# An early-fusion transformer layer: the row scales of an FFN tile behind its first rounding operations

## The chip, the cores and the metric

One core of one Trainium2 chip runs the whole program. The metric is the device time of one execution in microseconds. The kernel before took 1864.21 us (median of 3 runs, 1861.16 to 1866.62).

## What is computed

Sixteen images become 256 tokens each (a Sobel gradient size, summed over three channels), 512 text tokens are put behind them, and one transformer layer follows: attention with a single head over 768 tokens of width 256, and a gated FFN whose activations and weights are rounded to FP4 in blocks of 16.

```python
def fp4_quant_dequant(x):
    xb = x.reshape(shape[:-1] + (shape[-1] // BLOCK, BLOCK))
    scale = jnp.max(jnp.abs(xb), axis=-1, keepdims=True) / 6.0
    scale = jnp.maximum(scale, jnp.float32(1e-12))
    xn = xb / scale
    idx = jnp.searchsorted(_MID, jnp.abs(xn))
    q = _GRID[idx] * jnp.sign(xn) * scale
    return q.reshape(shape)

gate = fp4_linear(x, w_gate)          # 256 -> 704
y = fp4_linear(x, w_up)
h = jax.nn.silu(gate) * y
return fp4_linear(h, w_down)          # 704 -> 256, its input h rounded too
```

The change touches the rounding of the hidden activations `h`, 128 tokens x 704, with 44 blocks in a row.

## The kernel before

**Tiles and slots.** A batch has 768 tokens, 6 tiles of 128, taken in 3 pairs. The work is a software pipeline over 48 pairs: slot J does attention of pair J (`att`), the second normalisation and first rounding of pair J-1 (`prev`), gate and up products of pair J-3 (`ffn`), and the end of the FFN of pair J-4 (`old`), with preparation of pair J+3 and J+4. j = J mod 3. Each engine runs its own list of `slot` calls; what stands in a slot is in order by hand, and semaphores are the only ties between engines. From J = 6 on 36 slots run as 6 turns of a loop of 6 slots, and the last slots are written out.

**The path of an FFN tile.** TensorE's `gate_up(t, a)` gives half a (352 columns) of tile t. ScalarE applies silu (L471), VectorE multiplies with the up half (`gate`, L979; its end lets TensorE start the next half). `hidden_max` (L828) takes the largest of each block, `hidden_scales` makes the block scales (L834, L836) and the inverse (L992), which releases GpSimd's `ffn_arg_of` (L348: `gated` times inverse scales, into `ffn_v`). VectorE then rounds in five steps: `upper_half` (L843, waits for `ffn_arg`), `exponent` (L847), `rounding_constant` (L852), `add_constant` (L856) and `grid_value` (L860), which releases `ffn_value_of` on GpSimd: two products, one with `ffn_s_hi`, one with `ffn_s[.., 4]`, which TensorE turns and multiplies with the down weights. `finish` (L1016) scales the result by `down_s`.

**The row scales.** The block scales are split into a bf16 part and a remainder after division by the largest of the row. `row_scales` (L995 to L1007) does it in five VectorE instructions: maximum (L999), inverse (L1001), `down_s` (L1002), `ffn_s_hi` (L1004) and the remainder (L1006). It needs the block scales of L836 alone. Its results are read by GpSimd's two products behind L860 and by `finish`.

**Where things stand in VectorE's slot.** Tile 1 of pair J-4 opens the slot: gate(1,1), `hidden_scales`, `row_max(0)` (L966), `row_scales`, L843, L847, L852, `residual` (L973), L856, L860, `row_max(1)`. Tile 0 of pair J-3 closes it: gate(0,1), `hidden_scales`, `row_scales`, an image operation (L1169 at j = 1, L1176 at j = 2), gate(1,0), L843, L847, `finish` (L1016), L852, L856, L860, L973.

**GpSimd's order.** Behind `ffn_arg_of` of tile 0 comes, for images still to be done, one operation on 128 x 1536 numbers: L415 (j = 0), L417 (j = 1) or L424 (j = 2). Behind `ffn_arg_of` of tile 1 at j = 1 come L377 and L380 (128 x 512). At the other j nothing comes before `ffn_value_of`. The same rounding steps run for the pair of the `prev` stage, with `pair_v` and `pair_r`.

Of the kernel before, what the change touches and what calls it, by code (L numbers as in the profile page):

```python
# [63 lines left out]
def early_fusion_kernel(nc, x, txt, Wq, Wk, Wv, Wo, w_gate, w_up, w_down, out):  # L64
# [3 lines left out]
    with ExitStack() as ctx:  # L68
# [159 lines left out]
        def there(J, off, n=N):  # L228

            return not isinstance(J, int) or 0 <= J + off < n  # L230
# [580 lines left out]
        def _(dve):  # L811
            step = [0, 0, 0]

            def tick(ins):

                ins.then_inc(vec_step, 1)
                step[1] += 1
                return step_now()

            def step_now():  # L820
                return step[0] + step[1]

            def settle(mark=None):

                dve.wait_ge(vec_step, step_now() if mark is None else mark)

            def block_max(src, s):
                return tick(nc.vector.tensor_reduce(s, src.rearrange("p (n k) -> p n k", k=BLK), AX.X, ALU.max,  # L828
                                                    apply_absolute_value=True))

            def block_scales(s, mark):

                settle(mark)
                down = tick(nc.vector.tensor_scalar(s[:, 2], s[:, 0], TIE_DOWN / GRID_MAX, SCALE_MIN, ALU.mult,  # L834
                                                    ALU.max))
                tick(nc.vector.tensor_scalar(s[:, 1], s[:, 0], 1.0 / GRID_MAX, SCALE_MIN, ALU.mult, ALU.max))  # L836
                return down


            def upper_half(v, r):  # L840

                upper = v.bitcast(U16).rearrange("p (n two) -> p n two", two=2)[:, :, 1]
                return tick(nc.vector.tensor_scalar(r[:, 0].bitcast(U16), upper, 1, None, ALU.bitwise_or))  # L843

            def exponent(r, mark):
                settle(mark)
                return tick(nc.vector.tensor_scalar(r[:, 1].bitcast(U16), r[:, 0].bitcast(U16), EXP_HI, None,  # L847
                                                    ALU.bitwise_and))

            def rounding_constant(r, mark):  # L850
                settle(mark)
                return tick(nc.vector.tensor_scalar(r[:, 1], r[:, 1], 1.0, MAGIC, ALU.max, ALU.mult))  # L852

            def add_constant(r, mark):
                settle(mark)
                return tick(nc.vector.tensor_tensor(r[:, 0], r[:, 0], r[:, 1], ALU.add))  # L856

            def grid_value(r, mark, into=2):
                settle(mark)
                return nc.vector.tensor_tensor(r[:, into], r[:, 0], r[:, 1], ALU.subtract)  # L860
# [97 lines left out]
            def slot(J, b, j, par):  # L958
                att, prev, ffn, old = there(J, 0), there(J, -1), there(J, -3), there(J, -4)

                def row_max(t):

                    dve.wait_ge(energy_ready, 2 * J + t + 1)
                    if prev:
                        dve.wait_ge(prob_turned, 2 * (J - 1) + t + 1)
                    nc.vector.tensor_scalar(prob[:, t, :], energy_flat, neg_qk[:, 0:1], None, ALU.mult, ALU.min,  # L966
                                            accum_out=negmax[:, t:t + 1]).then_inc(max_ready, 1)

                def residual(a, t, bank):

                    q, ab = (j, par) if a is J else ((j - 1) % PAIRS, par if j else 1 - par)
                    dve.wait_ge(attended, 2 * a + t + 1)
                    nc.vector.scalar_tensor_tensor(h1[:, ab, 2 * q + t, :], rows[:, bank, 0:D], rinv[:, t:t + 1],  # L973
                                                   h[:, ab, 2 * q + t, :], ALU.mult, ALU.add).then_inc(attn_taken, 1)

                def gate(f, t, a):
                    dve.wait_ge(silu_ready, 4 * f + 2 * t + a + 1)
                    g = gated[:, t, a * HALF:(a + 1) * HALF]
                    nc.vector.scalar_tensor_tensor(g, gu[:, 1, 0:HALF], w_size[:, 3, 0:1], g, ALU.mult, ALU.mult)\  # L979
                        .then_inc(gated_ready, 1)  # L980

                def hidden_max(f, t):
                    dve.wait_ge(gated_ready, 4 * f + 2 * t + 2)
                    return block_max(gated[:, t], ffn_s[:, t, 0])

                def hidden_scales(f, t, mark):

                    s = ffn_s[:, t]
                    down = block_scales(s, mark)
                    plain = step_now()  # L990
                    settle(down)
                    nc.vector.reciprocal(s[:, 3], s[:, 2]).then_inc(ffn_scaled, 1)  # L992
                    return plain

                def row_scales(t, mark):  # L995

                    s = ffn_s[:, t]
                    settle(mark)
                    largest = tick(nc.vector.tensor_reduce(row_s[:, t, 0:1], s[:, 1], AX.X, ALU.max))  # L999
                    settle(largest)  # L1000
                    inverse = tick(nc.vector.reciprocal(row_s[:, t, 1:2], row_s[:, t, 0:1]))  # L1001
                    tick(nc.vector.tensor_tensor(down_s[:, t:t + 1], row_s[:, t, 0:1], w_size[:, 4, 0:1], ALU.mult))  # L1002
                    settle(inverse)
                    high = tick(nc.vector.tensor_scalar(ffn_s_hi[:, t], s[:, 1], row_s[:, t, 1:2], None, ALU.mult))  # L1004
                    settle(high)
                    tick(nc.vector.scalar_tensor_tensor(s[:, 4], s[:, 1], row_s[:, t, 1:2], ffn_s_hi[:, t],  # L1006
                                                        ALU.mult, ALU.subtract))  # L1007

                def finish(f, t, bank):

                    q = (j - 4) % PAIRS
                    bf, fp = batch_of(b, j, -4)
                    dve.wait_ge(down_ready, 2 * f + t + 1)
                    if t == 0 and there(J, -7):
                        dve.wait_ge(out_stored[q], 16 * bf)
                    nc.vector.scalar_tensor_tensor(res[:, q, t, :], rows[:, bank, 0:D], down_s[:, t:t + 1],  # L1016
                                                   h1[:, (par + fp) % 2, 2 * q + t, :], ALU.mult, ALU.add)\
                        .then_inc(down_taken, 1)
# [18 lines left out]

                if old:
                    gate(J - 4, 1, 1)
                    mark = hidden_scales(J - 4, 1, hidden_max(J - 4, 1))  # L1040
                if att:
                    row_max(0)
                if old:
                    row_scales(1, mark)
                if ffn and not att:
                    gate(J - 3, 0, 0)

                if old:
                    dve.wait_ge(ffn_arg, 2 * (J - 4) + 2)
                    dve.wait_ge(ffn_quantised, 4 * (J - 4) + 2)  # L1050
                    mark = upper_half(ffn_v[:, 1], ffn_r)
                    mark = exponent(ffn_r, mark)
                    mark = rounding_constant(ffn_r, mark)
                if prev:
                    residual(J - 1, 1, 1)
                if old:
                    mark = add_constant(ffn_r, mark)
                if old:
# [23 lines left out]
                if prev:  # L1082
                    dve.wait_ge(ln2_rstd, J - 1 + 1)
                    for t in range(2):
                        mark = tick(nc.vector.tensor_scalar(pair_x[:, t * D:(t + 1) * D], h1[:, pp, 2 * pq + t, :],
                                                            mean2[:, t:t + 1], rstd2[:, t:t + 1],
                                                            ALU.subtract, ALU.mult))
                if prev:
                    settle(mark)
                    mark = block_max(pair_x[:], pair_s[:, 0])  # L1090
# [50 lines left out]
                if prev:  # L1141
                    dve.wait_ge(pair_arg, J - 1 + 1)
                    mark = upper_half(pair_v[:], pair_r)
                if prev:
                    mark = exponent(pair_r, mark)
# [5 lines left out]
                if prev:  # L1151
                    mark = rounding_constant(pair_r, mark)
                    mark = add_constant(pair_r, mark)
# [7 lines left out]
                    normalise(1)  # L1161
                if ffn:
                    gate(J - 3, 0, 1)
                    mark = hidden_scales(J - 3, 0, hidden_max(J - 3, 0))
                    row_scales(0, mark)

                if j == 1 and has_batch(b + 2):
                    dve.wait_ge(vsum_ready, b + 2 + 1)
# [9 lines left out]
                if ffn:  # L1178
# [4 lines left out]
                    mark = upper_half(ffn_v[:, 0], ffn_r)  # L1183
                    mark = exponent(ffn_r, mark)
                if old:
                    finish(J - 4, 1, 1)
                if ffn:
                    mark = rounding_constant(ffn_r, mark)
                    mark = add_constant(ffn_r, mark)
                    grid_value(ffn_r, mark).then_inc(ffn_rounded, 1)  # L1190
# [5 lines left out]
            def around(turn_no):  # L1196
# [6 lines left out]
                step[1] = 0  # L1203

            run(dve, slot, weight, around)


# [24 lines left out]
```

## Time and profile before

| | before |
|---|---|
| runs, median (lowest to highest) | 1864.21 us (1861.16 to 1866.62) |
| span of the profiled execution | 1867.3 us |
| VectorE busy | 1631.2 us, 87%, 3871 instructions |
| TensorE busy (matmuls) | 1416.8 us, 76% |
| GpSimd busy | 885.5 us, 47%, 608 instructions |
| ScalarE busy | 847.1 us, 45% |
| DMA queue of the kernel's transfers | 7.9% of 16 engines |
| mean granted TensorE clock | 0.895 |

A timeline row gives the start (us from the span's start), the length in us, the engine (DVE is VectorE, ACT ScalarE, POOL GpSimd, PE TensorE), the line of the kernel, the operation, and what is written and read. In square brackets stands the idle time of the engine before it and what ended it. A row's length counts from issue to end, so an instruction that is held by something the profile doesn't name as a wait looks long.

### The profile page before, as it was taken

How to read it: one execution, taken by the hardware profiler on the slowest of the kernel's cores; microseconds unless marked ns; L12 is line 12 of the kernel's file. 1: busy time of each engine (PE TensorE's matmuls, PEld its weight loads, DVE VectorE, ACT ScalarE, POOL GpSimd, SP SyncE). 2: the span in 40 equal slices, each digit the busy share in tenths (PEclk: the TensorE clock that was granted, in tenths of full speed). 3: DMA queues.
4: the chain of work that ended last, by engine and by line, in shares of the span. 5: the costliest groups of instructions: out<-in, count | busy, mean ns of one | idle time of the engine just before them, and what ended most of it. 6: DMA issues, size and time to landing. Idle time of an engine off the chain costs nothing.

```text
span 1867.3 us, 30718 instructions
## 1 busy us (share of the span) xinstructions
PE 1416.8 (76%) x10450; PEld 1023.6 (55%) x10450; DVE 1631.2 (87%) x3871; ACT 847.1 (45%) x1095; POOL 885.5 (47%) x608
## 2 busy tenths in 40 slices
PE   1236577788778788878778787878778887889975
PEld 1114355556556566556556565556556655667653
DVE  0675779999999999999999999899999999998876
ACT  0214254545536364545536354545536454555421
POOL 1443534554545554454544555455554545454433
PEclk6557789989999999989989999989999899999998
DMA  2010010101001010101001010101001010000000
GB/s 83 34 51 25 6 38 14 38 20 37 21 19 46 12 43 21 37 22 36 22 19 46 12 42 22 37 21 36 24 18 47 12 40 24 12 12 13 6 12 17
DMA packets 33093, 51.35 MB, mean 28 GB/s; under 512 B 1670, under 2 KB 16294, under 8 KB 32934
## 3 DMA queue, kind: packets, MB, share of 16 engines
q1 hardware_dynamic: 32934, 49.26, 7.9%
q8 instruction: 97, 1.59, 0.4%
q14 instruction: 62, 0.51, 0.1%
HBM read 36.67 MB, written 12.58 MB: 26 GB/s over the span
## 4 chain that ended last, share of the span: by engine, by line
DVE 48%; issue 25%; PE 16%; ACT 4%; POOL 4%; DMA 2%; DVEq 1%; SPq 0%; POOLq 0%; ACTq 0%
DVE ffn_s_hi L1004 8%; PE gu L542 6%; PE energy L542 5%; DVE gated L979 4%; DVE ffn_s L828 4%; PE rows L542 4%; DVE prob L966 2%; DMA img<-in_x_dram 2%; DVE stats L1120 2%; DVE xn L1030 2%; DVE yT L865 2%; POOL rstd L386 2%; DVE stats L1069 1%; DVE ffn_r L856 1%; DVE ffn_r L843 1%
## 5 line engine op out<-in xcount | busy, mean ns | idle before, releaser
L542 PE MATMUL gu<-gT,xqT 128*128 128x352 f16 x1152 | 229.6, 341 | 218.7 <-DVE gated L979 218.1
L471 ACT ACTIVATE gated<-gu,w_size 128x352 f32<-128x352 f32 x192 | 106.3, 554 | 526.8 <-PE gu L542 522.7
L348 POOL TENSOR_TENSOR ffn_v<-ffn_r,ffn_s_hi 128x704 f16<-128x704 bf16 x96 | 131.9, 1374 | 363.2 <-DVE ffn_r L860 363.2
L542 PEld LDWEIGHTS gu<-gT,xqT 128*128 128x128 f16 x1152 | 110.3, 103 | 293.9 <-DVE gated L979 236.4
L542 PE MATMUL energy<-xnT,yT 128*128 128x512 f16 (+1 forms) x1152 | 233.1, 358 | 14.6 <-issue 7.3
L542 PE MATMUL gu<-uT,xqT 128*128 128x352 f16 x1152 | 241.8, 354 | 0.0
L542 PE MATMUL rows<-vo,probT 128*128 128x256 f16 x1728 | 217.5, 283 | 9.3 <-DVE vo L865 9.3
L542 PE MATMUL rows<-dT,hqT 128*128 128x256 f16 x1728 | 208.1, 276 | 17.1 <-DVE yT L865 12.3
L542 PEld LDWEIGHTS rows<-vo,probT 128*128 128x128 f16 x1728 | 176.4, 102 | 43.9 <-DVE vo L865 10.7
L542 PEld LDWEIGHTS rows<-dT,hqT 128*128 128x128 f16 x1728 | 168.8, 99 | 47.7 <-DVE yT L865 19.2
L458 ACT CAST probT<-turn 128x768 f16<-128x768 f32 x192 | 152.9, 796 | 81.9 <-PE turn L552 75.7
L348 POOL TENSOR_TENSOR ffn_v<-gated,ffn_s 128x704 f32<-128x704 f32 x96 | 133.2, 1387 | 114.4 <-DVE ffn_s L992 114.4
L542 PEld LDWEIGHTS energy<-xnT,yT 128*128 128x128 f16 x1152 | 119.2, 106 | 121.1 <-issue 43.2
L542 PEld LDWEIGHTS gu<-uT,xqT 128*128 128x128 f16 x1152 | 125.7, 109 | 81.0
L463 ACT ACTIVATE prob<-prob,negmax 128x768 f32<-128x768 f32 x96 | 89.6, 934 | 153.4 <-DVE prob L966 153.1
L1004 DVE TENSOR_SCALAR ffn_s_hi<-ffn_s,row_s 128x44 bf16<-128x44 f32 x96 | 159.2, 1658 | 0.0
L458 ACT COPY hqT<-turn 128x1536 f16<-128x1536 f16 x96 | 137.5, 1432 | 43.9 <-PE turn L678 42.4
L979 DVE SCALAR_TENSOR_TENSOR gated<-gu,w_size,gated 128x352 f32<-128x352 f32 x192 | 111.1, 579 | 51.5 <-ACT gated L471 39.6
L348 POOL TENSOR_TENSOR ffn_v<-ffn_r,ffn_s 128x704 f16<-128x704 bf16 x96 | 133.3, 1388 | 0.0
L966 DVE TENSOR_SCALAR_CACHE_REDUCE prob<-energy,neg_qk 128x768 f32<-128x768 f32 x96 | 93.6, 975 | 23.4 <-PE energy L542 23.3
L348 POOL TENSOR_TENSOR pair_v<-pair_r,pair_s 128x512 f32<-128x512 bf16 x48 | 55.2, 1150 | 114.9 <-DVE pair_r L860 114.9
L678 PE MATMUL turn<-ident,ffn_v 128*128 128x128 f16 x1152 | 81.9, 220 | 31.6 <-DVE xnT L865 21.6
(138 smaller groups left out, 2996.5 us busy)
## 6 DMA issues: line engine op xcount, KB each, us to landing
img<-in_x_dram SPq DMA_DIRECT2D x16, 768.0 KB
out_dram<-res SPq DMA_DIRECT2D x48, 256.0 KB, 2.1
img<-in_x_dram SPq DMA_DIRECT2D x32, 381.0 KB
h<-in_txt_dram SPq DMA_DIRECT2D x32, 256.0 KB, 2.7
w_in<-in_L_ffn_w_gate_dram SPq DMA_DIRECT2D x1, 704.0 KB
w_in<-in_L_ffn_w_up_dram SPq DMA_DIRECT2D x1, 704.0 KB
w_in<-in_L_ffn_w_down_dram SPq DMA_DIRECT2D x1, 704.0 KB
w_in<-in_L_attn_Wq_dram SPq DMA_DIRECT2D x1, 256.0 KB, 2.8
```

Of the source, the lines that this page charges most:

```text
L348: return nc.gpsimd.tensor_tensor(o.rearrange("p (n k) -> p n k", k=BLK), a.rearrange("p (n k) -> p n k", k=BLK), s.unsqueeze(2).broadcast_ ...
L386: nc.gpsimd.tensor_tensor(rstd2[:], var2[:, 3], half_pow[:], ALU.pow).then_inc(ln2_rstd, 1)
L458: nc.scalar.copy(dst, src).then_inc(done, 1)
L463: nc.scalar.activation(prob[:, t, :], prob[:, t, :], ACT.Exp, bias=negmax[:, t:t + 1], scale=-1.0, accum_out=rowsum[:, t:t + 1]).then_inc( ...
L471: nc.scalar.activation(gated[:, t, a * HALF:(a + 1) * HALF], gu[:, 0, 0:HALF], ACT.Silu, scale=w_size[:, 2, 0:1]).then_inc(silu_ready, 1)
L542: return nc.tensor.matmul(o, l, r, start=first, stop=last)
L678: last = nc.tensor.matmul(turn16[:, q, c * P:(c + 1) * P], hq[:, t, q, at:at + P], ident16[:], start=c == 0, stop=True, is_transpose=True, ...
L828: return tick(nc.vector.tensor_reduce(s, src.rearrange("p (n k) -> p n k", k=BLK), AX.X, ALU.max, apply_absolute_value=True))
L865: nc.vector.tensor_tensor(dst, src, hi, ALU.subtract).then_inc(done, 1)
L966: nc.vector.tensor_scalar(prob[:, t, :], energy_flat, neg_qk[:, 0:1], None, ALU.mult, ALU.min, accum_out=negmax[:, t:t + 1]).then_inc(max_ ...
L979: nc.vector.scalar_tensor_tensor(g, gu[:, 1, 0:HALF], w_size[:, 3, 0:1], g, ALU.mult, ALU.mult)\
L1004: high = tick(nc.vector.tensor_scalar(ffn_s_hi[:, t], s[:, 1], row_s[:, t, 1:2], None, ALU.mult))
```

## The change

`row_scales` is called at other places of VectorE's list. For tile 1 it moves from behind `row_max(0)`, ahead of L843, to behind L852 and `residual`, ahead of L856. For tile 0 it moves from directly behind `hidden_scales` to behind L843, L847 and `finish(J - 4, 1, 1)`, ahead of L852. The mark on which it waits is kept in a variable of its own, `plain`. No instruction is added or taken away.

```diff
@@ -1037,11 +1037,9 @@
 
                 if old:
                     gate(J - 4, 1, 1)
-                    mark = hidden_scales(J - 4, 1, hidden_max(J - 4, 1))
+                    plain = hidden_scales(J - 4, 1, hidden_max(J - 4, 1))
                 if att:
                     row_max(0)
-                if old:
-                    row_scales(1, mark)
                 if ffn and not att:
                     gate(J - 3, 0, 0)
 
@@ -1053,6 +1051,8 @@
                     mark = rounding_constant(ffn_r, mark)
                 if prev:
                     residual(J - 1, 1, 1)
+                if old:
+                    row_scales(1, plain)
                 if old:
                     mark = add_constant(ffn_r, mark)
                 if old:
@@ -1161,8 +1161,7 @@
                     normalise(1)
                 if ffn:
                     gate(J - 3, 0, 1)
-                    mark = hidden_scales(J - 3, 0, hidden_max(J - 3, 0))
-                    row_scales(0, mark)
+                    plain = hidden_scales(J - 3, 0, hidden_max(J - 3, 0))
 
                 if j == 1 and has_batch(b + 2):
                     dve.wait_ge(vsum_ready, b + 2 + 1)
@@ -1185,6 +1184,7 @@
                 if old:
                     finish(J - 4, 1, 1)
                 if ffn:
+                    row_scales(0, plain)
                     mark = rounding_constant(ffn_r, mark)
                     mark = add_constant(ffn_r, mark)
                     grid_value(ffn_r, mark).then_inc(ffn_rounded, 1)
```

## Rows read from the trace of the kernel before

**Rows 1.** The page: its head, and busy time by engine.

```profile
span 1867.3 us, 30718 instructions
...
PE 1416.8 (76%) x10450; PEld 1023.6 (55%) x10450; DVE 1631.2 (87%) x3871; ACT 847.1 (45%) x1095; POOL 885.5 (47%) x608
```

**Rows 2.** Groups of VectorE's instructions by form: total us, mean ns, idle before.

```profile
L1004 DVE TENSOR_SCALAR ffn_s_hi<-ffn_s,row_s 128x44 bf16<-128x44 f32 x96 | 159.2, 1658 | 0.0
...
L1002 DVE TENSOR_TENSOR down_s<-row_s,w_size 128x1 f32<-128x1 f32 x96 | 84.9, 885 | 0.0
```

**Rows 3.** Timeline (start us, length us), row scales with GpSimd idle, loop's turn.

```profile
981.58 1.02 DVE L966 TENSOR_SCALAR_CACHE_REDUCE prob<-energy,neg_qk 128x768 f32<-128x768 f32 x1 [0.93 <-PE energy L542]
...
982.52 0.20 DVE L999 TENSOR_REDUCE row_s<-ffn_s 128x1 f32<-128x44 f32 x1
...
982.95 0.25 DVE L1004 TENSOR_SCALAR ffn_s_hi<-ffn_s,row_s 128x44 bf16<-128x44 f32 x1
...
983.43 0.53 DVE L843 TENSOR_SCALAR ffn_r<-ffn_v 128x704 uint16<-128x704 uint16 x1
```

**Rows 4.** Timeline, tile 1 at j = 2: GpSimd's product, row scales, L843.

```profile
944.98 1.39 POOL L348 TENSOR_TENSOR ffn_v<-gated,ffn_s 128x704 f32<-128x704 f32 x1 [0.58 <-DVE ffn_s L992]
...
945.66 0.19 DVE L999 TENSOR_REDUCE row_s<-ffn_s 128x1 f32<-128x44 f32 x1
...
946.75 0.52 DVE L843 TENSOR_SCALAR ffn_r<-ffn_v 128x704 uint16<-128x704 uint16 x1
```

**Rows 5.** Timeline, tile 1 at j = 1: GpSimd's image addition, L843, L847.

```profile
908.97 1.27 POOL L380 TENSOR_TENSOR grad<-grad 128x512 f32<-128x512 f32 x1
...
910.23 0.52 DVE L843 TENSOR_SCALAR ffn_r<-ffn_v 128x704 uint16<-128x704 uint16 x1
...
910.78 0.34 DVE L847 TENSOR_SCALAR ffn_r<-ffn_r 128x704 uint16<-128x704 uint16 x1
```

**Rows 6.** Timeline, start-up: VectorE and GpSimd instructions that meet.

```profile
194.01 2.61 DVE L1169 SCALAR_TENSOR_TENSOR smooth<-img,vsum 128x1536 f32<-128x1536 f32 x1
194.96 4.93 POOL L417 TENSOR_TENSOR vdiff<-img 128x1536 f32<-128x1536 f32 x1
...
222.08 2.58 POOL L348 TENSOR_TENSOR w_in<-stage,wscale 128x1408 f32<-128x1408 bf16 x1 [2.46 <-DVE stage L860]
...
222.52 2.42 DVE L843 TENSOR_SCALAR pair_r<-pair_v 128x512 uint16<-128x512 uint16 x1
```

**Rows 7.** Timeline: L843 and L402 on the pair's rounding.

```profile
923.48 0.42 DVE L843 TENSOR_SCALAR pair_r<-pair_v 128x512 uint16<-128x512 uint16 x1
...
923.70 3.48 POOL L402 TENSOR_TENSOR vsum<-img 128x1536 f32<-128x1536 f32 x1
```

**Rows 8.** Timeline, tile 0 at j = 0: L415 on GpSimd, L843.

```profile
1003.08 3.42 POOL L415 TENSOR_TENSOR grad<-grad 128x1536 f32<-128x1536 f32 x1
...
1007.26 0.52 DVE L843 TENSOR_SCALAR ffn_r<-ffn_v 128x704 uint16<-128x704 uint16 x1
```

**Rows 9.** Timeline, tile 0 at j = 1: L417 on GpSimd, L843.

```profile
933.10 3.43 POOL L417 TENSOR_TENSOR vdiff<-img 128x1536 f32<-128x1536 f32 x1
...
938.94 0.52 DVE L843 TENSOR_SCALAR ffn_r<-ffn_v 128x704 uint16<-128x704 uint16 x1
```

**Rows 10.** Timeline, tile 0 at j = 2: L424 on GpSimd, L843.

```profile
967.93 2.75 POOL L424 TENSOR_TENSOR grad<-smooth 128x1536 f32<-128x1536 f32 x1
...
973.09 0.52 DVE L843 TENSOR_SCALAR ffn_r<-ffn_v 128x704 uint16<-128x704 uint16 x1
```

**Rows 11.** List of VectorE's waits: us in total, times, longest.

```profile
DVE gated L979 <- ACT gated L471: 39.6, 40, 6.6
```

**Rows 12.** Timeline: L834 of tile 1, and a wait of gate(1,1).

```profile
943.89 0.55 DVE L834 TENSOR_SCALAR ffn_s<-ffn_s 128x44 f32<-128x44 f32 x1
...
1084.45 0.58 DVE L979 SCALAR_TENSOR_TENSOR gated<-gu,w_size,gated 128x352 f32<-128x352 f32 x1 [1.30 <-ACT gated L471]
```

**Rows 13.** Timeline, tail: gate(1,0) waits for ScalarE.

```profile
1721.33 0.58 DVE L979 SCALAR_TENSOR_TENSOR gated<-gu,w_size,gated 128x352 f32<-128x352 f32 x1 [0.61 <-ACT gated L471]
```

## The prediction

> **What bounds the kernel.** Read first the page's busy shares: VectorE 87%, TensorE 76%, the others below half; from 300 to 1680 us VectorE has next to no idle time, so a microsecond more or less in its queue is a microsecond of the kernel, unless a wait swallows it [rows 1]. Then the groups of its instructions. Writing 44 numbers per partition at L1004 lasts 1,658 ns on average and multiplying a single number at L1002 885 ns [rows 2]. Neither works that long. Third, the timeline around one tile with VectorE and GpSimd side by side. With GpSimd idle the five instructions of the row scales need 0.91 us together, from the start of L999 (982.52) to that of L843 (983.43) [rows 3]. With GpSimd at work L1002 and L1004 end when GpSimd's instruction ends. They wait for something the two engines share; reductions, reciprocals and everything with a PSUM operand (L966, L979, L1016, L973) keep their length beside GpSimd. So the busy time of L1004 is mostly waiting in disguise, and the question is whether what takes its place in the queue has to wait for the same GpSimd instruction.
>
> **Tile 1, ordinary (26 in the steady part, 4 in the tail).** The order is hidden scales, L966, row scales, L843. Before, the row scales begin at 945.66 and L843 at 946.75, 1.09 us behind; GpSimd's product (ffn_arg), on which L843 waits, ends at 944.98 + 1.39 = 946.37 [rows 4]. So 0.73 of the 1.09 us lay under a wait that L843 has anyway. After: L843 starts at about 946.40, the 0.03 being what such a wait takes to be noticed (an estimate: VectorE's instructions follow their releasers within some hundredths in these rows). It gains 0.35. The row scales now stand behind L973, where GpSimd waits for L860 and nothing hides them: they cost the 0.91 us of [rows 3]. Everything queued behind them (L856, L860, the GpSimd products that wait for L860, row_max(1)) is late by 0.91 - 0.35 = **+0.56 us**. 26 x 0.56 = +14.6 us.
>
> **Tile 1 with image work behind the product (j = 1, 14 tiles).** GpSimd runs L377 and then L380, from 908.97 to 910.24; now L1004 is held by the one and L1006 by the other, and L843 starts at 910.23, L847 ends at 911.12 [rows 5]. After: L843 stands at that place. Does GpSimd hold it too? One row says so: at 222.52 the same operation of the pair took 2.42 us and ended at 224.94, 0.28 behind GpSimd's 224.66 [rows 6]. Free it takes 0.42 [rows 7], so being held hides 0.14 of it, and the 0.52 us form ends 0.38 behind its releaser. L377 ends just before 908.97, so L843 ends at about 909.3; L380 is held for it (ends about 910.4), L847 ends 0.34 - 0.14 = 0.20 behind, about 910.6. Gain 0.53, cost 0.91: +0.38 us, x 14 = +5.3 us.
>
> **Tile 0 (40 tiles with a long image operation behind the product).** At j = 0, L415 runs to 1006.50. Before: held through it, then L1006, L979, and L843 from 1007.26 to 1007.78. After: L979 runs beside GpSimd as soon as ScalarE's half is there, L843 is held and ends at 1006.50 + 0.38 = 1006.88. Gain 0.90, cost 0.91: +0.01, x 14 = +0.1 us [rows 8]. At j = 1 the image operation L1169 of VectorE (two SBUF inputs) moves ahead in time, and it and GpSimd exclude each other: at 194.01 they met, and L417 took 4.93 instead of 3.43 us [rows 6, 9]. So L417 ends 1.50 later, at 938.03, and L843 at 938.41 instead of 939.46: gain 1.05, cost 0.91, -0.14 us. At j = 2 L1176 against L424 gives 970.68 + 1.50 + 0.38 = 972.56 for 973.61, again -0.14 [rows 10]. 26 x -0.14 = -3.6 us. So the removed stall of 1.3 to 3.5 us at L1004 returns at L843: GpSimd's queue, not L1004, sets when rounding can go on.
>
> The Trainium skill has a rule for the one row on which this rests. SBUF — State Buffer, section "Who interferes with whom": a tensor_scalar in a two-port mode, or a VectorE operation with two SBUF inputs, takes the port pair shared with GpSimd for its whole length, and whoever issues first holds the other up. By it L843 (tensor_scalar, SBUF to SBUF) is held, as in the row at 222.52; were it not, the sum would be that of the second rival.
>
> **What comes back.** gate(1,0) (L979) no longer stands behind the row scales; it can run up to 4 us earlier, so gate_up(1,1) on TensorE and the last silu do too. ScalarE's silu makes VectorE wait 39.6 us in 40 places [rows 11]; about 17 us in 20 places of the list of waits lie in the steady part, the two longest (6 us each) at the very end and are untouched. Where gate(1,1) waits under about 0.9 us nothing comes back, since L834 behind it is then held by GpSimd's second product anyway (0.55 for 0.18 us at 943.89). Ten waits of 1.0 to 1.4 us, such as 1.30 at 1084.45, give some 0.5 each [rows 12]: -5.2 us. Three waits of L966 for TensorE at the loop's turn (0.93 at 981.58) and one of 0.3 vanish as TensorE runs ahead [rows 3]: -3.2 us.
>
> **Tail (8 pairs without image work).** Tile 0: gate(1,0) waits for ScalarE, 0.61 us at 1721.33, whatever stands before it, so the row scales were free and now cost the whole 0.91 in 6 tiles; the other two give +0.1 and +0.6 [rows 13]: +6.2 us. Tile 1: four or five at 0.56, the rest near 0: +3.0. Later waits on ScalarE swallow perhaps 2 (estimate). +7.2 us. The first 262 us have no FFN tile.
>
> **Sum:** 14.6 + 5.3 + 0.1 - 3.6 - 5.2 - 3.2 + 7.2 = **+15.2 us**. The profiled span is 1867.3 us (0.2% over the runs' median), after it would be 1882.5; on the median, 1864.2 + 15.2 = **1879.4 us**. No DMA is moved, and SP, ScalarE and TensorE keep their order. Bounds: the 0.91 is measured with nothing beside it, so little room; the tile 0 term lies between -0.21 (VectorE first at the port) and +0.01 each; the returns between nothing (+8.4) and all 17 us (-11.8).
>
> **Rivals.** (1) *Nothing comes back*, and the tail swallows nothing: 15.2 + 8.4 + 2 = +25.6, 1889.8 us. For it: a silu that is early finds VectorE late. Against: VectorE's waits are real idle time. (2) *L843 is not held* and runs beside GpSimd; only L847 waits. For it: most pair rows show 0.42 us with a GpSimd record beside it, as 923.48 with L402 from 923.70; against: there L843 began first, and the row at 222.52 [rows 6, 7]. L847 would end 0.20 behind GpSimd: tile 0 gives 1.44 - 0.91 at j = 0 and 1.60 - 0.91 otherwise, tile 1 at j = 1 1.08 - 0.91. In place of 0.1 - 3.6 + 5.3 stand -7.4 - 17.9 - 2.4: -14.3 in all, 1849.9 us, *faster*. It decides as soon as L843 passes GpSimd in tile 0. (3) *All of ScalarE's waits return*: +15.2 - 11.8 = +3.4, 1867.6 us, within 0.3%. (4) *The held time simply vanishes*, as the group list suggests: 96 x (1.66 - 0.25) = 135 us at L1004 alone, 1729 us [rows 2, 3]; against it, L843 needs the same GpSimd instruction to end. (5) *The row scales are held at their new place too*, so that the change does not do what it says; against it, GpSimd has then nothing to run but what waits for L860.
>
> **How the numbers follow.** A measurement here tells 0.3% (5.6 us) from no change. Forecast 0.64 (of which 0.04 falls within 0.3%), rival 1 0.12, rival 2 0.12, rival 3 0.10, rival 4 and 5 0.02 in all, counted as faster. Slower: 0.60 + 0.12 = 0.72; same 0.04 + 0.10 = 0.14; faster 0.14. Range: from rival 3 and a little under it to rival 1, 1863 to 1890 us, which leaves out rivals 2 and 4.
>
> **What the profile would show.** L1004 at 0.25 us everywhere, L1002 and L1006 at 0.3 or less; ffn_r L843 at 3 to 5 us in tile 0 of the steady part and about 1.7 in tile 1 at j = 1 (L847 then 1.3); L417 or the product before it lengthened by L1169; gate_up waiting far less for gated; L992 to the end of L860 0.56 us longer in plain tile 1, 0 to 0.14 shorter in tile 0. I am wrong if ffn_r L843 stays at 0.52 us in tile 0, or if VectorE's waits grow elsewhere.

## The result, and the profile after

| | before | after |
|---|---|---|
| median of the runs | 1865.4 us (6 runs, 1861.2 to 1869.8) | 1875.9 us (6 runs, 1872.4 to 1879.6) |
| ratio | | 1.0058, 95% interval 1.0038 to 1.0077 |
| span of the profiled execution | 1867.3 us | 1873.0 us |

The change makes the kernel slower by 0.6%, 10.5 us by the medians. The page of the changed kernel, its head and the busy shares, beside [rows 1]:

```profile
span 1873.0 us, 30718 instructions
...
PE 1414.8 (76%) x10450; PEld 1019.6 (54%) x10450; DVE 1580.5 (84%) x3871; ACT 846.2 (45%) x1095; POOL 922.8 (49%) x608
```

VectorE's busy time fell by 51 us and the kernel got slower: most of what left was time in which an instruction was held, and it came back in part as another hold and in part as a named wait. VectorE's groups by form in the changed kernel (total us, mean ns, idle before), beside [rows 2]:

```profile
L843 DVE TENSOR_SCALAR ffn_r<-ffn_v 128x704 uint16<-128x704 uint16 x96 | 179.2, 1867 | 37.9 <-POOL ffn_v L348 37.8
...
L847 DVE TENSOR_SCALAR ffn_r<-ffn_r 128x704 uint16<-128x704 uint16 x96 | 46.3, 482 | 3.3
L1006 DVE SCALAR_TENSOR_TENSOR ffn_s<-ffn_s,row_s,ffn_s_hi 128x44 f32<-128x44 f32 x96 | 25.4, 265 | 3.4
L1004 DVE TENSOR_SCALAR ffn_s_hi<-ffn_s,row_s 128x44 bf16<-128x44 f32 x96 | 23.7, 246 | 0.0
...
L1002 DVE TENSOR_TENSOR down_s<-row_s,w_size 128x1 f32<-128x1 f32 x96 | 13.5, 140 | 0.0
```

L1004 lost 135.5 us and L1002 71.4; L843 gained 129.5 busy (it took 0.52 us each before, as in [rows 8 to 10]) and 37.8 of waiting for GpSimd's product.

**Tile 1, ordinary.** The timeline of the changed kernel at the tile of [rows 4] (start us, length us):

```profile
943.40 1.39 POOL L348 TENSOR_TENSOR ffn_v<-gated,ffn_s 128x704 f32<-128x704 f32 x1 [0.58 <-DVE ffn_s L992]
944.08 0.08 DVE L966 DVE_READ_ACCUMULATOR prob<-energy,neg_qk 128x1 f32 x1
...
944.81 0.53 DVE L843 TENSOR_SCALAR ffn_r<-ffn_v 128x704 uint16<-128x704 uint16 x1 [0.65 <-POOL ffn_v L348]
...
946.41 0.19 DVE L999 TENSOR_REDUCE row_s<-ffn_s 128x1 f32<-128x44 f32 x1
...
947.29 0.52 DVE L856 TENSOR_TENSOR ffn_r<-ffn_r 128x704 bf16<-128x704 bf16 x1
```

L843 starts 0.73 us behind the start of L966's last part (944.08), where before it started 1.09 behind it (945.66, the moment at which L999 began), and 0.02 after the product's end. So it comes 0.36 us earlier. The row scales take 0.88 us at their new place (946.41 to 947.29), with nothing beside them. Net +0.54 us from L992 to the end of L860.

**Tile 1 at j = 1**, the changed kernel beside [rows 5], and **tile 0 at j = 0**, beside [rows 8]:

```profile
1012.58 1.27 POOL L377 TENSOR_TENSOR grad<-grad 128x512 f32<-128x512 f32 x1
1012.66 1.57 DVE L843 TENSOR_SCALAR ffn_r<-ffn_v 128x704 uint16<-128x704 uint16 x1 [0.66 <-POOL ffn_v L348]
1013.93 1.43 POOL L380 TENSOR_TENSOR grad<-grad 128x512 f32<-128x512 f32 x1
1014.26 1.29 DVE L847 TENSOR_SCALAR ffn_r<-ffn_r 128x704 uint16<-128x704 uint16 x1
```

```profile
1001.01 3.43 POOL L415 TENSOR_TENSOR grad<-grad 128x1536 f32<-128x1536 f32 x1
1001.11 0.58 DVE L979 SCALAR_TENSOR_TENSOR gated<-gu,w_size,gated 128x352 f32<-128x352 f32 x1 [1.52 <-ACT gated L471]
1001.61 3.22 DVE L843 TENSOR_SCALAR ffn_r<-ffn_v 128x704 uint16<-128x704 uint16 x1
1004.86 0.34 DVE L847 TENSOR_SCALAR ffn_r<-ffn_r 128x704 uint16<-128x704 uint16 x1
```

Two holds take turns in the first: L843 is held by L377 and ends 0.38 behind it (1014.23 for 1013.85); L380 is held by L843 (1.43 for 1.27 us); L847 is held by L380 and ends 0.19 behind it. In the second L843 is held through L415 and ends 0.39 behind it (1004.83 for 1004.44).

**Tile 0 at j = 1**, beside [rows 9]; L1168 is L1169 of the kernel before:

```profile
930.28 1.70 DVE L1168 SCALAR_TENSOR_TENSOR smooth<-img,vsum 128x1536 f32<-128x1536 f32 x1
930.45 2.77 POOL L348 TENSOR_TENSOR ffn_v<-gated,ffn_s 128x704 f32<-128x704 f32 x1 [1.27 <-DVE ffn_s L992]
...
932.72 0.58 DVE L979 SCALAR_TENSOR_TENSOR gated<-gu,w_size,gated 128x352 f32<-128x352 f32 x1 [0.74 <-ACT gated L471]
...
933.18 3.43 POOL L417 TENSOR_TENSOR vdiff<-img 128x1536 f32<-128x1536 f32 x1
933.25 3.74 DVE L843 TENSOR_SCALAR ffn_r<-ffn_v 128x704 uint16<-128x704 uint16 x1
```

VectorE is first at the port: L1168 runs at once, the product takes 2.77 instead of 1.39 us, L417 follows with its own 3.43, and L843 is held by it to 936.99.

**Waits.** VectorE's and TensorE's lists in the changed kernel (us in total, times, longest), beside [rows 11]:

```profile
DVE gated L979 <- ACT gated L471: 66.1, 49, 6.6
...
DVE ffn_r L843 <- POOL ffn_v L348: 37.8, 54, 1.5
```

```profile
PE gu L542 <- DVE gated L979: 108.6, 44, 3.7
```

and TensorE's in the kernel before:

```profile
PE gu L542 <- DVE gated L979: 218.1, 80, 4.0
```

TensorE waits half as long for the gate: in the timelines gate(1,0) stands 3.6 us nearer to L992 at j = 0 and j = 2 and 4.4 at j = 1. ScalarE's waits grew in sum, but they now stand ahead of gate(1,0) in tile 0, where VectorE would be held anyway; ahead of gate(1,1) only loop turns and the tail have any.

**Where the 10.5 us are.** Stretches from L992 to the end of L860 of a tile, and from there to the next L992, summed over the two timelines and subtracted:

| piece | forecast | traces |
|---|---|---|
| tile 1, 26 plain tiles, with TensorE's waits at the loop's turn | +14.6 - 3.2 | +11.3 us |
| tile 1, 14 tiles at j = 1 | +5.3 | +5.8 |
| tile 0, 14 tiles at j = 0 | +0.1 | 0.0 |
| tile 0, 26 tiles at j = 1 and 2 | -3.6 | -7.3 |
| between L860 of tile 0 and the next tile (ScalarE's waits) | -5.2 | -6.1 |
| between L860 of tile 1 and the next tile | 0 | -1.7 |
| tail | +7.2 | +7.0 |
| sum | +15.2 | +9.1 |
| start-up, before the first FFN tile | 0 | -3.4 |

(The rows are rounded one by one.) The start-up contains none of the moved instructions. The first L992 came at 262.8 us in the profile before and between 258 and 264 in those of the changed kernel and of the six kernels below that keep GpSimd's work whole, in no order of speed: it is the spread of single executions, and why the two spans differ by 5.7 us only. The +9.1 of the rest is what the change does, and the medians' +10.5 (interval 7.1 to 14.4) agrees.

### The profile page after: what moved, and what is told of

It is laid out like the page before. It is cut to its first block, busy times and chain, and to the rows that moved or that the text cites. A ratio compares the mean times of both kernels' runs of the same rounds, so it can differ in the third digit from the quotient of the medians.

```text
span 1873.0 us, 30718 instructions
## 1 busy us (share of the span) xinstructions
PE 1414.8 (76%) x10450; PEld 1019.6 (54%) x10450; DVE 1580.5 (84%) x3871; ACT 846.2 (45%) x1095; POOL 922.8 (49%) x608
## 4 chain that ended last, share of the span: by engine, by line
DVE 44%; issue 24%; POOL 16%; PE 10%; DMA 2%; ACT 2%; DVEq 1%; POOLq 0%; SPq 0%; ACTq 0%
POOL ffn_v L348 8%; DVE ffn_r L843 7%; PE gu L542 5%; PE rows L542 2%; POOL grad L415 2%; DVE ffn_r L856 2%; DMA img<-in_x_dram 2%; DVE gated L979 2%; DVE prob L966 2%; DVE h L973 2%; DVE ffn_r L847 2%; DVE ffn_s L828 2%; POOL rstd L386 2%; DVE stats L1069 2%; POOL pair_v L348 2%
## 5 line engine op out<-in xcount | busy, mean ns | idle before, releaser
L542 PE MATMUL gu<-gT,xqT 128*128 128x352 f16 x1152 | 222.1, 333 | 108.8 <-DVE gated L979 108.6
L348 POOL TENSOR_TENSOR ffn_v<-ffn_r,ffn_s_hi 128x704 f16<-128x704 bf16 x96 | 131.7, 1372 | 341.7 <-DVE ffn_r L860 341.7
L542 PE MATMUL energy<-xnT,yT 128*128 128x512 f16 (+1 forms) x1152 | 245.7, 372 | 52.0 <-DVE prob L966 41.3
L348 POOL TENSOR_TENSOR ffn_v<-gated,ffn_s 128x704 f32<-128x704 f32 x96 | 169.0, 1760 | 108.2 <-DVE ffn_s L992 108.2
L542 PE MATMUL rows<-vo,probT 128*128 128x256 f16 x1728 | 211.0, 278 | 12.3 <-DVE vo L865 10.0
L542 PE MATMUL gu<-uT,xqT 128*128 128x352 f16 x1152 | 219.6, 330 | 0.0
L843 DVE TENSOR_SCALAR ffn_r<-ffn_v 128x704 uint16<-128x704 uint16 x96 | 179.2, 1867 | 37.9 <-POOL ffn_v L348 37.8
L542 PEld LDWEIGHTS rows<-vo,probT 128*128 128x128 f16 x1728 | 172.1, 100 | 44.8 <-DVE vo L865 11.7
L979 DVE SCALAR_TENSOR_TENSOR gated<-gu,w_size,gated 128x352 f32<-128x352 f32 x192 | 111.2, 579 | 76.9 <-ACT gated L471 66.1
L678 PE MATMUL turn<-ident,ffn_v 128*128 128x128 f16 x1152 | 91.0, 224 | 109.9 <-POOL ffn_v L348 84.5
L542 PEld LDWEIGHTS gu<-uT,xqT 128*128 128x128 f16 x1152 | 119.6, 104 | 71.6
L678 PEld LDWEIGHTS turn<-ident,ffn_v 128*128 128x128 f16 x1152 | 69.0, 99 | 141.9 <-issue 57.1
L348 POOL TENSOR_TENSOR ffn_v<-ffn_r,ffn_s 128x704 f16<-128x704 bf16 x96 | 132.9, 1384 | 0.0
L348 POOL TENSOR_TENSOR pair_v<-pair_r,pair_s 128x512 f32<-128x512 bf16 x48 | 55.1, 1148 | 114.9 <-DVE pair_r L860 114.9
```

The costliest lines, as they stand in the source:

```text
L348: return nc.gpsimd.tensor_tensor(o.rearrange("p (n k) -> p n k", k=BLK), a.rearrange("p (n k) -> p n k", k=BLK), s.unsqueeze(2).broadcast_ ...
L542: return nc.tensor.matmul(o, l, r, start=first, stop=last)
L678: last = nc.tensor.matmul(turn16[:, q, c * P:(c + 1) * P], hq[:, t, q, at:at + P], ident16[:], start=c == 0, stop=True, is_transpose=True, ...
```

## The experiments

### One tile alone

Tile 1 alone moved, tile 0 as before (`t1_only`), and the reverse (`t0_only`):

```diff
 # t1_only, against the changed kernel
-                    plain = hidden_scales(J - 3, 0, hidden_max(J - 3, 0))
+                    mark = hidden_scales(J - 3, 0, hidden_max(J - 3, 0))
+                    row_scales(0, mark)
...
-                    row_scales(0, plain)
 # t0_only, against the kernel before
-                    mark = hidden_scales(J - 3, 0, hidden_max(J - 3, 0))
-                    row_scales(0, mark)
+                    plain = hidden_scales(J - 3, 0, hidden_max(J - 3, 0))
...
+                    row_scales(0, plain)
                     mark = rounding_constant(ffn_r, mark)
```

> The row scales move in tile 1 alone; tile 0 stays as before. Theory (each tile pays 0.91 us at the new place and gets back only what the wait for GpSimd's product had not covered): +0.55 us in 26 plain tiles, +0.4 in 14 at j = 1, +2 to 3 in the tail, and nothing comes back from ScalarE's waits, as gate(1,0) stands where it stood: +20 us against before, slower than the full change. Rival (the loss comes from tile 0, where VectorE's image operation now meets GpSimd's product at the port): within 3 us of before.

> The row scales move in tile 0 alone; tile 1 stays as before. Theory: -0.28 us in 26 tiles, 0 in 14, about -6 from ScalarE's waits that vanish and -3 from TensorE's at the loop's turn, +5 to 6 in the tail: -8 to -12 us against before, faster than both kernels. Rival (the loss comes from tile 0): +10 us, as the full change.

`t1_only` took 1883.5 us against 1864.9: ratio 1.0111 (1.0091 to 1.0132), +20.7 us by the ratio. `t0_only` took 1851.7: ratio 0.9940 (0.9922 to 0.9958), -11.2 us. So the change is a loss in tile 1 and a gain in tile 0, and the rival that put the loss into tile 0's meeting at the port is out. By tile the two traces repeat the table: in `t1_only` +0.55 and +0.39 us (medians), in `t0_only` 0.01 and twice -0.28. One part was wrong: tile 1 alone costs next to nothing in the tail (+0.3 us in that trace, expected 2 to 3).

Whether the two parts add up to the whole is less clear. By the ratios they give +9.5 us, with some 4 us of interval on each; by the medians +5.4; and between the traces, start-up apart, 15.5 - 11.0 = +4.5, where the whole change gives +9.1. One piece of that gap can be named: the 2.7 us at the loop's turn come back in `t1_only` and in `t0_only` alike, but in the whole change only once. Most of the rest lies in the tail.

### The row scales of tile 1 twice

```diff
                     row_scales(1, plain)
+                    row_scales(1, plain)
```

> The changed kernel with the row scales of tile 1 computed twice at the new place (five more instructions in 48 tiles, the same values written again). Theory: nothing hides them there, 0.91 us each in the 40 tiles of the steady part: +36 us against the changed kernel, about +46 us against before; every tile 1 longer by 0.9 us from L992 to the end of L860. Rival (VectorE has slack at that place, the row scales are free and the loss has another cause): within 5 us of the changed kernel.

1919.7 us against 1861.9 of before, ratio 1.0309 (1.0285 to 1.0332); against the changed kernel, by the two ratios, +47 us. In the 40 tiles of the steady part the trace shows 34.8 us, 0.87 each, and 10 more in the tail, which the expectation had left out. In VectorE's timeline the second pass begins 0.89 us behind the first:

```profile
1072.90 0.19 DVE L999 TENSOR_REDUCE row_s<-ffn_s 128x1 f32<-128x44 f32 x1
...
1073.79 0.19 DVE L999 TENSOR_REDUCE row_s<-ffn_s 128x1 f32<-128x44 f32 x1
...
1074.67 0.52 DVE L856 TENSOR_TENSOR ffn_r<-ffn_r 128x704 bf16<-128x704 bf16 x1
```

VectorE has no slack at this place: 0.9 us more of its work is 0.9 us more of the kernel.

### GpSimd's long image operations cut

```diff
-  nc.gpsimd.tensor_tensor(grad[:, 0], grad[:, 0], grad[:, 1], ALU.add)
+  nc.gpsimd.tensor_tensor(grad[:, 0, :, :, 0:8], grad[:, 0, :, :, 0:8], grad[:, 1, :, :, 0:8], ALU.add)
```

and in the same way for L417 and L424; the first image is kept whole (the diff shows the cut alone). The kernel leaves out most of the image tokens from the second image on.

> The changed kernel, with GpSimd's three long image operations L415, L417 and L424 cut to 8 columns of 256 from the second image on, so that the image tokens are not computed. Theory (it is these operations that hold L843 through the port): ffn_r L843 falls from a mean of 1.87 us to below 0.7, tile 0 gets shorter by 2.5 to 3.2 us from L992 to the end of L860, -100 to -110 us against the changed kernel, -90 to -100 against before. Rival (L843 is slow at its new place for another reason, for instance because it follows a reciprocal or waits for GpSimd's semaphore late): L843 keeps its length and the time falls by less than 20 us.

> The kernel before with the same three operations cut. Theory: L1004 falls from 1.66 to about 0.4 us, tile 0 gets shorter by 2.5 to 3.2 us, -105 to -120 us against before. With the hold gone from both kernels the change costs 0.4 to 0.5 us more at j = 0 in tile 0 than it did, so that it is slower by 15 to 25 us here instead of 10. Rival (the change is bad only because L843 takes over the hold): without the hold it makes no difference.

The changed kernel so cut took 1752.1 us, ratio to before 0.9406 (0.9391 to 0.9422); the kernel before so cut 1730.4, ratio 0.9283 (0.9264 to 0.9303). ffn_r L843 (L847 in this file), first with the change and then without it:

```profile
L847 DVE TENSOR_SCALAR ffn_r<-ffn_v 128x704 uint16<-128x704 uint16 x96 | 66.2, 690 | 37.3 <-POOL ffn_v L348 37.1
```

```profile
L847 DVE TENSOR_SCALAR ffn_r<-ffn_v 128x704 uint16<-128x704 uint16 x96 | 49.7, 517 | 0.0
...
L1008 DVE TENSOR_SCALAR ffn_s_hi<-ffn_s,row_s 128x44 bf16<-128x44 f32 x96 | 42.1, 438 | 0.0
```

L843 fell from 1.87 to 0.69 us and, in the other kernel, L1004 (L1008 there) from 1.66 to 0.44, and neither instruction was touched. So both were held by the same operations, and the hold passed from the one to the other. The gain was larger than expected in both (-122 us by the two ratios and -133.5); part of it is a start-up 5 to 9 us shorter. The trace agrees with the expected 2.5 to 3.2 us in tile 0 (3.15, 3.14 and 2.46).

Without the hold the change costs 21.7 us by the medians (1752.1 - 1730.4). That was expected, but not for its stated reason: tile 0 at j = 0 costs 0.00 and not 0.4 to 0.5. Between the two traces tile 1 costs 19.9 us (17.1 in the whole change), 2.4 come back between tiles (7.8) and 4.6 in tile 0 (7.3), and the tail costs 6.1. So the larger loss is mostly of returns that fail: with the operations cut, VectorE waits only 24.4 us in 22 places for ScalarE even without the change, and there is little to give back.

### The part that needs no port left at the old place

`row_scales` cut in two: the maximum and the inverse stay early, down_s, ffn_s_hi and the remainder go to the new place; in tile 0 alone (`split_t0`, tile 1 as before) and in both.

```diff
                     plain = hidden_scales(J - 3, 0, hidden_max(J - 3, 0))
+                    inverse = row_first(0, plain)      # L999, L1001
...
-                    row_scales(0, plain)
+                    row_rest(0, inverse)               # L1002, L1004, L1006
```

> Tile 1 as before. In tile 0 the maximum (L999) and the inverse (L1001) stay directly behind hidden_scales, where VectorE waits for GpSimd's product anyway, and only down_s, ffn_s_hi and the remainder stand ahead of L852. Theory: the two need no port and are free there, 0.31 us of the 0.91 in 48 tiles: 13 to 15 us below the run with tile 0 moved whole, about -24 us against before. Rival (VectorE isn't what limits any more once tile 0 is repaired, TensorE is): no more than 3 us below that run.

> Both tiles moved as in the change, but the maximum and the inverse stay early in both: directly behind hidden_scales in tile 0, behind row_max(0) in tile 1. Theory: 0.31 us in 48 + 44 tiles less than the full change, about -28 us from it, -17 us against before; and 7 us slower than with tile 1 as before, since the late part (0.60 us) costs 0.25 more in tile 1 than the 0.35 it cost there. Rival (TensorE limits): as the run with only tile 0 split.

1844.7 us, ratio 0.9911 (0.9891 to 0.9931), and 1842.4 us, ratio 0.9892 (0.9874 to 0.9910): both beat both kernels. Against `t0_only`, `split_t0` gained 5.4 us by the ratios (7.0 by the medians) where 13 to 15 were expected. Between the two traces it gained 12.3, start-up apart: 0.36 us per tile at j = 0 but 0.23 at j = 1 and 2, 11 us in the steady part. The two ratios' intervals leave some 5 us either way, and why the runs show less than the traces stays open. The timeline at j = 1 shows why a tile gains less there than at j = 0 (L1012 and L1014 are L999 and L1001, L1185 is L1169):

```profile
1022.11 0.14 DVE L1012 TENSOR_REDUCE row_s<-ffn_s 128x1 f32<-128x44 f32 x1
1022.27 1.39 POOL L348 TENSOR_TENSOR ffn_v<-gated,ffn_s 128x704 f32<-128x704 f32 x1 [1.26 <-DVE ffn_s L992]
1022.28 0.17 DVE L1014 RECIPROCAL row_s<-row_s 128x1 f32<-128x1 f32 x1
1022.39 2.88 DVE L1185 SCALAR_TENSOR_TENSOR smooth<-img,vsum 128x1536 f32<-128x1536 f32 x1
...
1023.61 4.95 POOL L417 TENSOR_TENSOR vdiff<-img 128x1536 f32<-128x1536 f32 x1
```

The two early instructions let GpSimd go first. L1185 is held by the product, L417 by L1185, and L417 ends 6.80 us behind the start of L992 (1021.76) instead of 6.67 in the changed kernel (936.61 for 929.94). Who is first at the port is worth 0.13 us a tile.

`split_both` was expected 7 us behind `split_t0` and is level with it. In its steady part it is 3.5 us behind, mostly 0.18 in a plain tile 1 where theory had 0.25, but the tail gives 3.3 back. The 0.07 between the two is a wrong size of the late part: it takes 0.53 us and not 0.60, since L1004 no longer waits for the inverse and starts 0.07 us behind L1002 instead of 0.12. The same 0.05 or so is why tile 0 gained 0.36 at j = 0 and not 0.31. That the two differ at all isn't shown by the runs. The rival, TensorE as the new limit, had `split_t0` within 3 us of `t0_only`; the tiles of the trace speak against it.

### down_s behind L860

From `split_both`, L1002 moved out of `row_rest` to behind `grid_value` in both tiles (and a wait for it in the last slots).

```diff
                     grid_value(ffn_r, mark).then_inc(ffn_rounded, 1)
+                    row_down(0)                        # L1002
```

> As the run with both tiles split, but down_s (L1002), which only the final scaling reads, is computed behind L860 in both tiles. Theory: 0.12 us leave the part on which L860 waits; in tile 0 nothing is paid behind it, since L834 of the next tile is held by GpSimd's second product there anyway (0.99 for 0.18 us in the changed kernel). So 0.12 us x 40 in tile 0, about nothing in tile 1: -4 to -6 us against the run with both tiles split, about -25 against before. Rival (L1002 is itself held by the product that starts at L860's end, 1.3 us each, as it was in the kernel before): +50 us or more.

1839.6 us, ratio 0.9871 (0.9850 to 0.9893). The rival is out: in the list of groups the instruction (L1025 here) takes 152 ns, since it starts ahead of GpSimd's product.

```profile
L1025 DVE TENSOR_TENSOR down_s<-row_s,w_size 128x1 f32<-128x1 f32 x96 | 14.6, 152 | 0.0
```

A tile of either kind is shorter by 0.06 to 0.07 us, not 0.12, and seven of the fourteen of tile 1 at j = 1 are longer by 0.20. The timelines of `split_both` and then of this kernel show why it isn't 0.12 (L1020 and L1019 are L1004):

```profile
1029.35 0.15 DVE L1019 TENSOR_TENSOR down_s<-row_s,w_size 128x1 f32<-128x1 f32 x1
1029.42 0.24 DVE L1020 TENSOR_SCALAR ffn_s_hi<-ffn_s,row_s 128x44 bf16<-128x44 f32 x1
```

```profile
1030.34 0.24 DVE L1019 TENSOR_SCALAR ffn_s_hi<-ffn_s,row_s 128x44 bf16<-128x44 f32 x1
```

In `split_both` down_s kept L1004 back by 0.07 us only, and with down_s gone L1004 starts where down_s had stood (0.39 and 0.40 us behind the start of `finish`). The 0.12 had been read where L1004 still waited for the inverse. In the steady part the traces of the two differ by 0.5 us, as 3.6 us of other waits came in between tile 1 and tile 0 at j = 0, and the intervals don't tell them apart either. Both are well below before, this one by 1.3%.

## Why the prediction held, and where it did not

- **What bounds the kernel.** VectorE's queue: shown by the doubled row scales, 0.87 us of kernel per 0.89 us of VectorE.
- **The busy time of L1004 is a hold, and L843 inherits it.** Shown twice, by L843's 3.2 and 3.7 us beside L415 and L417 and by the cut operations. The single row at 222.52 [rows 6] told the truth; the pair rows at 0.42 us [rows 7] had begun before the image operation beside them. The Trainium skill's rule (SBUF — State Buffer, "Who interferes with whom") that whoever issues first keeps the pair of ports agrees with all of these rows: in tile 0 at j = 1 VectorE first gives the product 2.77 us, GpSimd first gives L1169 2.88. But a GpSimd row beside it doesn't make a hold by itself: 28 of the pair's L843, that at 923.48 among them, ran at 0.42 us under another GpSimd row that had begun earlier and ended later:

```profile
923.04 0.88 POOL L392 TENSOR_TENSOR rstd<-var,half_pow 128x2 f32<-128x2 f32 x1 [2.04 <-DVE var L956]
```

Every hold read here was by a GpSimd operation on 512 numbers a partition or more, this one works on two; what sets L392 apart isn't tested.
- **Tile 1, +0.56 and +0.38 us:** measured +0.54 and +0.38 (medians). The steps, L843 0.35 earlier and 0.91 us unhidden, came out at 0.36 and 0.88.
- **Tile 0 at j = 0, +0.01:** measured +0.01.
- **Tile 0 at j = 1 and 2, -0.14:** the term that was mis-sized. It measured -0.27 and -0.28 (medians), 3.7 us in the sum. I had taken the row at 194.01, where GpSimd was first and L417 grew by 1.50. In the changed kernel VectorE was first, by 0.17 us; the product absorbed the meeting and ended 1.38 us late, and L417 followed unlengthened. `split_t0`, where GpSimd is first, puts L417's end 0.13 us later, so this order is most of the difference, and the row scales at 0.88 for 0.91 us are the rest; the -0.21 that I had named as the lower end fell short by 0.06.
- **What comes back, -5.2 and -3.2:** measured -6.1 and, at the loop's turn, -2.7 (three tiles 1 at j = 0 came out at -0.30, -0.25 and -0.49 us instead of +0.54). For the first, that gate(1,0) in tile 0 is the cause shows in `t1_only`, where ScalarE's waits stay (39.5 us in 37 places) and only 0.6 us returns between tile 0 and the next tile. For the second the prediction had the cause wrong, or half of it: in `t1_only` gate(1,0) stands where it stood, and the same three waits of L966 are gone and the same three tiles read -0.30, -0.25 and -0.48. They are gone in `t0_only` too, so either move alone removes them; how isn't tested. A further 1.7 us between tile 1 and tile 0 had no term; 1.4 of it stands in `t1_only` and none in `t0_only`.
- **Tail, +7.2:** measured +7.0, and the agreement is partly luck. In the whole change the tiles 0 are longer by 4.0 us (forecast 6.2) and the tiles 1 by 2.8 (3.0), and later waits swallowed next to nothing (2 expected). Moved alone, tile 0 gave +5.2 and tile 1 +0.3, so the two don't simply add there.
- **The sum,** +15.2 against +9.1 in the traces and +10.5 in the medians. Rival 2 (L843 not held) and rival 4 (the held time vanishes) are refuted by L843's rows; rival 1 by the missing waits at gate(1,1) and by its +25.6; rival 3 by the 6.1 and 2.7 us that returned of some 20, and by its +3.4, both outside 7.1 to 14.4. Rival 5 is refuted by L1004 at 246 ns.
- **The signs of being wrong.** One of them came true by the letter: VectorE's waits did grow elsewhere, L979's for ScalarE from 39.6 to 66.1 us and L843's for GpSimd from nothing to 37.8. It was a poor sign, since the sum itself has L843 waiting in tile 1 and gate(1,0) running as soon as ScalarE's half is there.

## What to carry to other kernels

When an instruction is long because another engine holds something it shares, moving it away hands the hold to the next instruction of the same kind in the queue; the time to gain is what stood behind the hold and needn't have, and the price is whatever had been running under it. So leave under a hold the instructions that don't need the shared thing, as in the split kernels, and count for each place what hides it: the same move was worth -0.3 us in one tile and cost 0.5 in the other. A group's busy time can't tell holding from working; the timeline of both engines side by side can.

## What the hardware showed beyond that

- A held instruction is a little cheaper than its length behind the release: L843 (0.52 us alone) ended 0.38 us behind GpSimd's instruction, L847 (0.34) 0.19 behind.
- Where the same three instructions met, L348, L1169 and L417, 0.12 to 0.17 us of head start at the port decided whether the product (2.77 for 1.39 us) or L417 (4.95 for 3.43) looked slow; the total moved by 0.13 us.
- At a release a waiting VectorE instruction went ahead of the GpSimd instruction already queued behind the one that ended: L843 ran between L377 and L380, and L1185 between the product and L417.
